# Cross attention on one core: work done once spread over the first pair, and tiles turned behind the probabilities

## The edit

- The load of `xT` is issued ahead of that of `wout_heads`.
- TensorE runs 7 matmuls of 512 columns on a cleared tile before the first real one, and 7 more before `QM` (`keep_warm`); their results are not read.
- `VW1` to `VW3`, `XG`, `KT01`, `V0`, `V1`, and the split of `Wout`, move from the prologue into the first pair's body. `G1` and `G2` move behind the first `MsT` and `KT2`. The copies out of `CA0` and `CA1` move from VectorE to ScalarE, with their banks.
- In every pair that has a next one, TensorE turns the tiles of unit 1 (`turn_tiles(at, 1)`) after `turn_probs(unit(at, 2))` instead of before it. The turning of the third attention's probabilities (`turn_probs3`) moves into the last weighing of the pair before, and its copy moves up.
- In the last pair, unit 1 is weighed before the second output projection, its tiles are turned within it, and the copy of the tiles stands ahead of the exponentials of unit 2.

```diff
-    return (end * ["hsT0"] + ["PV0"] + end * ["out0"] + front * ["KT2"] + end * ["out1"] + ["PV1"]
-            + front * ["KT01"] + front * ["MsT"] + ["PV2", "PV3"])
...
-RING_A = Ring(["k2T", "G0", "G1", "G2", "QM", "MT", "QT01", "V0", "V1", "XG"],
-              of_a(0, 1), of_a(1, 1), of_a(1, 0), ["P3T"])
-RING_D = Ring(["v2T", "VW0", "VW1", "CA0", "VW2", "VW3", "CA1", "MsT", "KT2", "KT01"],
-              of_d(0, 1), of_d(1, 1), of_d(1, 0), ["out0", "out1"])
+    out1 = end * ["out1"]
+    return (end * ["hsT0"] + ["PV0"] + end * ["out0"]
+            + (["KT2"] + out1 + ["PV1", "KT01", "MsT"] if front else ["PV1"] + out1)
+            + ["PV2", "PV3"])
+
+
+RING_A = Ring(["k2T", "G0", "CA0", "CA1", "QM", "MT", "G1", "QT01", "G2"],
+              ["XGa", "V0a", "V1a"] + of_a(0, 1), of_a(1, 1), of_a(1, 0), ["P3T"])
+RING_D = Ring(["v2T", "VW0", "MsT", "KT2"],
+              ["VW1", "KT01a", "PV0", "VW2", "VW3"] + of_d(0, 1)[1:], of_d(1, 1), of_d(1, 0),
+              ["out0", "out1"])
+FIRST = At(0, 0, 0, "first")
...
             sp.dma_start(wv_ca[:], Wv_ca).then_inc(loaded_wv_ca, 16)
+            load_xT(0)
             sp.dma_start(wout_heads[:], Wout_heads).then_inc(loaded_wh, 16)
-            load_xT(0)
             load_ctx(0)
...
-            sp.wait_ge(a_filled, RING_A.no("prologue", "XG")[0] + 1)
+            sp.wait_ge(a_filled, RING_A.no(FIRST, "XGa")[0] + 1)
...
-            sp.wait_ge(d_drained, RING_D.no("prologue", "VW3")[0] + 1)
+            sp.wait_ge(d_drained, RING_D.no(FIRST, "VW3")[0] + 1)
...
+            pool.wait_ge(m_step, 9)
             low_weight(wk, wk_r, CP - 1, 1)
+            pool.wait_ge(placed, 1)
             low_weight(wv, wv_r, CP - 1, 2)
-            low_weight(wout, wout_r, XC - 1, 3)
...
                     low(at, ctxT, ctxT_r, CTX_SPLIT, ctx_split)
+                    if at.kind == "first":
+                        low_weight(wout, wout_r, XC - 1, 3)
                     stack_m(at)
...
+            def ca_rows_out(n):
+
+                src = piece("prologue", f"CA{n}")
+                copy(ca_rows[:, 8 * n:8 * n + 8, :],
+                     src.bitcast(BF16).rearrange("p (b q) -> p b q", b=8)).then_inc(a_drained, 1)
+
             setup("k2T")
             setup("G0")
-            setup("G1")
+            act.wait_ge(loaded_xT, 16)
+            copy(xT_r[0][:], xT[:]).then_inc(x_split, 1)
             act.wait_ge(loaded_wq, 16)
             copy(wq_r[:, 0:XC], wq[:]).then_inc(wq_split, 1)
-            setup("G2")
-            act.wait_ge(loaded_xT, 16)
-            copy(xT_r[0][:], xT[:]).then_inc(x_split, 1)
+            ca_rows_out(0)
+            ca_rows_out(1)
+            front("prologue", "QM")
+            front("prologue", "MT")
             act.wait_ge(loaded_ctx, 16)
             copy(ctxT_r[0][:], ctxT[:]).then_inc(ctx_split, 1)
-            front("prologue", "QM")
             act.wait_ge(zeroed, 1)
             act.wait_ge(loaded_wk, 16)
             high_weight(wk, wk_r, CP - 1)
-            front("prologue", "MT")
             act.wait_ge(loaded_wv, 16)
             high_weight(wv, wv_r, CP - 1)
+            setup("G1")
             front("prologue", "QT01")
-            values(piece("prologue", "V0"), 0, 0)
-            values(piece("prologue", "V1"), 0, 1)
-            front("prologue", "XG")
-            act.wait_ge(loaded_wout, 16)
-            high_weight(wout, wout_r, XC - 1)
+            setup("G2")
+
+            def first_part(at):
+
+                exps_turned(unit(at, 0))
+                front(at, "XGa")
+                copy_tiles(at, 0)
+                exps_turned(unit(at, 1))
+                values(piece(at, "V0a"), 0, 0)
+                high_x(at)
+                values(piece(at, "V1a"), 0, 1)
+                high_ctx(at)
+                act.wait_ge(loaded_wout, 16)
+                high_weight(wout, wout_r, XC - 1)
...
+            def later_part(at):
+                more = at.kind != "last"
                 if more:
                     high_x(at)
-                if not first:
-                    values_before(at, 0)
-                    values_before(at, 1)
+                values_before(at, 0)
+                values_before(at, 1)
+                copy_probs3(at)
                 if more:
                     high_ctx(at)
                 exps_turned(unit(at, 0))
-                if not first:
-                    high_hidden(at, 0)
-                    copy_probs3(at)
+                high_hidden(at, 0)
                 copy_tiles(at, 0)
-                if not first:
-                    high_hidden(at, 1)
+                high_hidden(at, 1)
                 exps_turned(unit(at, 1))
+
+            def body(at):
+                more = at.kind != "last"
+                if at.kind == "first":
+                    first_part(at)
+                else:
+                    later_part(at)
+                if not more:
+                    copy_tiles(at, 1)
                 exps(unit(at, 2), 0, KEYS)
-                copy_tiles(at, 1)
-                if more:
+                if more:
+                    copy_tiles(at, 1)
                     front(at, "QM")
                 copy_turned(unit(at, 2))
...
+            v.memset(ca_less[:].bitcast(U32), 0).then_inc(cleared, 1)
             v.memset(scores3[:], 0.0)
             v.memset(bias_row[:, :, T:], 0.0).then_inc(bias_made, 1)
             v.memset(bias_row[:, :, 0:T], 1.0).then_inc(bias_made, 1)
             v.memset(ca_now[:].bitcast(U32), 0)
-            v.memset(ca_less[:].bitcast(U32), 0)
             v.memset(ca_stack[:, :, :, T * len(CA_PART):], 0.0).then_inc(ca_split, 1)
...
             extra_values()
+            low_x()
+            low_wq()
+            dve.wait_ge(a_drained, RING_A.no("prologue", "CA1")[0] + 1)
+            pick_ca(0)
+            stack_m()
             values_out(0)
-            low_wq()
-            values_out(1)
-            low_x()
-            ca_rows_out(piece("prologue", "CA0"), 0).then_inc(d_drained, 1)
-            dve.wait_ge(d_drained, RING_D.no("prologue", "CA0")[0] + 1)
-            pick_ca(0)
-            values_out(2)
-            stack_m()
-            values_out(3)
-            ca_rows_out(piece("prologue", "CA1"), 1).then_inc(d_drained, 1)
+            front("prologue", "MsT")
             low_ctx()
-            front("prologue", "MsT")
             maxima(0, S)
-            split_max(At(0, 0, 0, "first"), 0)
+            split_max(FIRST, 0)
+            place(FIRST, 0)
             front("prologue", "KT2")
-            place(At(0, 0, 0, "first"), 0)
-            front("prologue", "KT01")
...
@@ -988,9 +1007,14 @@
                 if not first:
                     low_hidden(at, 0)
                 split_max(at, 1)
-                if more:
+                if first:
+                    values_out(1)
+                elif more:
                     norm(at, 0)
                 place(at, 1)
+                if first:
+                    front(at, "KT01a")
+                    norm(at, 0)
                 if not first:
                     low_hidden(at, 1)
                 if not more:
@@ -998,12 +1022,19 @@
                 over_heads(at, 0)
                 if not first:
                     finish(at, 0, 1 - at.par)
-                if more:
+                if first:
+                    values_out(2)
+                elif more:
                     front(at, "KT2")
                 maxima(unit(at, 2), KEYS)
-                if not first:
+                if first:
+                    values_out(3)
+                    front(at, "KT2")
+                if more and not first:
                     finish(at, 1, 1 - at.par)
                 norm(at, 1)
+                if not more:
+                    finish(at, 1, 1 - at.par)
                 over_heads(at, 1)
                 softmax3_start(at)
                 maxima(unit(at, 3), KEYS)
...
-            def values_out(n):
-
-                dst = fill_d("prologue", f"VW{n}")
+            def values_out(n, chunks=range(NC)):
+
+                at = "prologue" if n == 0 else FIRST
+                dst = fill_d(at, f"VW{n}") if chunks[0] == 0 else bank_d[RING_D.no(at, f"VW{n}")[1]]
                 pe.wait_ge(loaded_wh, 16)
                 pe.wait_ge(bias_made, 2)
                 got_d("prologue", "v2T")
-                for c in range(NC):
+                for c in chunks:
                     rows = KC if c < NC - 1 else BIAS_ROW + 1
                     last = mm(dst[:, 0:HID],
                               v2_blocks[0:rows, c, 4 * n:4 * n + 4, :].rearrange("p b n -> p (b n)"),
                               wout_heads[0:rows, c, :], start=c == 0, stop=c == NC - 1)
-                last.then_inc(d_filled, 1)
+                if chunks[-1] == NC - 1:
+                    last.then_inc(d_filled, 1)
             def turn_ca(n):
                 pe.wait_ge(ca_split, 4 + len(CA_PART))
-                dst = fill_d("prologue", f"CA{n}")
```

(182 more changed lines are left out.)

## The program it belongs to

```python
indices = np.linspace(0, CROSS_ATTENTION_DIM - 1, unet_size).astype(np.int64)
query = hidden_states @ Wq          # hidden_states (16, 128, 320), Wq (320, 320)
keyt = enc @ Wk                     # enc = context without its last 4 tokens (16, 124, 192)
valt = enc @ Wv
hs = _mha(query, keyt, valt)        # 8 heads of 40
ca_q1 = jnp.einsum('btc,th->bch', ca, Wq_ca)[:, indices, :]   # ca = the last 4 tokens
ca_hs1 = _mha(ca_q1, residual, residual)                      # residual = hidden_states
ca_q2 = ca_hs1 @ Wq
ca_k2 = ca @ Wk_ca
ca_v2 = ca @ Wv_ca
ca_hs2 = _mha(ca_q2, ca_k2, ca_v2)
out = (hs + ca_hs2) @ Wout + b_out + residual
```

## The kernel as it stood

| | before |
|---|---|
| time, median of 3 runs | 245.96 us |
| profiled execution, its own time | 246.47 us |
| its span, first to last instruction | 244.7 us |
| TensorE matmul (PE) busy | 220.2 us, 90% |
| weight load (PEld) busy | 192.6 us, 79% |
| VectorE (DVE) busy | 172.4 us, 70% |
| ScalarE (ACT) busy | 134.3 us, 55% |
| GpSimd (POOL) busy | 56.6 us, 23% |
| TensorE's mean granted clock | 0.972 |
| chain that ended last | PE 65%, DVE 14%, ACT 12%, issue 4% |

### Profiler output for the unedited kernel

How to read it: one execution, slowest core, us unless ns; L and a number is a source line. 1 busy time by engine, 2 the same in 40 slices (tenths; PEclk the granted TensorE clock), 3 DMA queues, 4 the chain that set the end, 5 groups by cost and what they waited for, 6 DMA issues and landing times.

```text
span 244.7 us, 5757 instructions
## 1 busy us (share of the span) xinstructions
PE 220.2 (90%) x1802; PEld 192.6 (79%) x1802; DVE 172.4 (70%) x496; ACT 134.3 (55%) x456; POOL 56.6 (23%) x147
## 2 busy tenths in 40 slices
PE   2997694789999999999999999999999999999783
PEld 2975692569977997799779978898889887987682
DVE  2337887448795878587868877697859785878542
ACT  2384016175657474748473866387446845664760
POOL 6302307203320333031403060216012600210010
PEclk9999977599999999999999999999999999999999
DMA  7952038994004400251014200520062002000001
GB/s 174 285 176 67 5 120 224 198 198 148 3 1 125 131 25 0 74 154 52 1 55 159 60 0 31 184 60 0 27 188 60 0 27 80 0 0 29 27 3 54
DMA packets 11773, 19.60 MB, mean 80 GB/s; under 512 B 1438, under 2 KB 7934, under 8 KB 11758
## 3 DMA queue, kind: packets, MB, share of 16 engines
q1 hardware_dynamic: 11199, 18.27, 26.9%
q10 hardware_dynamic: 558, 1.14, 1.9%
HBM read 14.16 MB, written 2.62 MB: 69 GB/s over the span
## 4 chain that ended last, share of the span: by engine, by line
PE 65%; DVE 14%; ACT 12%; issue 4%; POOL 2%; DMA 1%; DVEq 0%; SPq 0%; POOLq 0%; ACTq 0%
PE bank_a L1064 11%; PE bank_d L1259 11%; ACT probs L639 9%; PE scores L1216 6%; PE turned L1059 5%; PE bank_d L1064 5%; PE bank_a L1146 4%; PE bank_d L1059 4%; PE scores L1188 3%; PE bank_d L1111 3%; PE bank_d L1312 2%; PE scores L1059 2%; DVE neg_max L825 2%; DVE k_last L812 2%; PE turned L1204 2%
## 5 line engine op out<-in xcount | busy, mean ns | idle before, releaser
L639 ACT ACTIVATE probs<-scores,neg_max 128x124 f32<-128x124 f32 x128 | 44.6, 375 | 10.2 <-DVE neg_max L825 10.2
L825 DVE TENSOR_REDUCE neg_max<-scores 128x4 f32<-128x512 f32 (+1 forms) x64 | 41.4, 677 | 6.2 <-PE scores L1216 4.0
L628 ACT ACTIVATE probsT<-turned 128x512 f32<-128x512 f32 x32 | 17.4, 594 | 28.8 <-PE turned L1204 28.8
L1259 PE MATMUL bank_d<-v_sb,probsT 124*128 124x40 f32 x256 | 30.6, 278 | 0.0
L1259 PEld LDWEIGHTS bank_d<-v_sb,probsT 124*128 124x128 f32 x256 | 30.4, 192 | 0.0
L1064 PE MATMUL bank_a<-xT_r,wq_r 128*120 128x256 f32 (+1 forms) x192 | 26.7, 288 | 1.6 <-DVE xT_r L764 1.6
L639 ACT ACTIVATION_READ_ACCUMULATOR probs<-scores,neg_max 128x1 f32 x128 | 27.9, 218 | 0.0
L1064 PEld LDWEIGHTS bank_a<-xT_r,wq_r 128*120 128x120 f32 (+1 forms) x192 | 23.5, 179 | 3.3 <-issue 3.1
L544 ACT ACTIVATE probsT<-turned 124x512 f32<-124x512 f32 x32 | 17.5, 597 | 12.9 <-PE turned L1059 12.9
L1216 PE MATMUL scores<-k_blocks,qT 120*128 120x372 f32 (+2 forms) x96 | 24.6, 394 | 0.0
L1312 PE MATMUL bank_d<-wout_r,hsT_r 128*128 128x320 f32 x128 | 22.9, 319 | 1.0 <-DVE hsT_r L923 1.0
(11 more groups left out here) (130 smaller groups left out, 417.0 us busy)
## 6 DMA issues: line engine op xcount, KB each, us to landing
xT<-in_x_cols SPq DMA_DIRECT2D x8, 384.0 KB, 4.1
x_h<-in_x_heads SPq DMA_DIRECT2D x8, 360.0 KB, 3.6
x_sb<-in_x SPq DMA_DIRECT2D x8, 320.0 KB, 3.2
vw_stack<-vw_part SPq DMA_DIRECT2D x16, 160.0 KB, 6.2
out<-out_sb SPq DMA_DIRECT2D x16, 160.0 KB, 1.8
ctxT<-in_ctx_cols SPq DMA_DIRECT2D x8, 256.0 KB, 4.1
wq<-in_Wq ACTq DMA_DIRECT2D x1, 528.0 KB, 10.4
wqT<-in_WqT ACTq DMA_DIRECT2D x1, 506.2 KB, 7.0
```

The lines of the kernel that those rows point to most:

```text
L628: nc.scalar.activation(probsT[:, 4 * half:4 * half + 4, :], turned[half].rearrange("k (h q) -> k h q", h=4), ACT.Exp) \
L639: last = nc.scalar.activation(probs[:, h, 0:keys], scores[half][:, k * keys:(k + 1) * keys], ACT.Exp, bias=neg_max[:, h:h + 1], accum_out= ...
L825: v.tensor_reduce(neg_max[:, 4 * half:4 * half + 4], scores[half][:, 0:4 * keys].rearrange("q (h k) -> q h k", h=4), AX.X, ALU.max, negate ...
L1259: last = mm(dst[:, h * D:(h + 1) * D], probsT[0:keys, h, :], v_sb[0:keys, at.par, b, h * D:(h + 1) * D], start=True, stop=True)
```

## On the chip

Change in run time: -2.7%.

| | before | after |
|---|---|---|
| time, median | 245.73 us (4 runs, 245.5 to 246.05) | 239.12 us (4 runs, 237.71 to 240.04) |
| ratio, with its 95% interval | | 0.9725 [0.9674, 0.9777] |
| profiled execution, its own time | 246.47 us | 237.71 us |
| its span | 244.7 us | 235.8 us |
| PE / DVE / ACT busy | 220.2 / 172.4 / 134.3 us | 219.3 / 167.8 / 136.3 us |

The kernel is 6.6 us faster, which is clear of noise.

The account below looks back on a forecast made before the run. TensorE was taken to bound the looped pairs, with room ahead of them and in one wait per pair. Savings of 8.5 (prologue and first body) + 2.0 (looped pairs) + 1.2 (last pair) = 11.7 us gave 234.3 us, range 230 to 239.5.

Parts of the forecast that it names:

- the three terms of the sum: Whole kernel: savings of 8.5 us in prologue and first body, 2.0 in the looped pairs, 1.2 in the last pair.
- Prologue and first body: Up to the first body's end: 4.5 us of hole, 2.5 clock, 2 faster start and earlier QM, less 0.5 waits: 8.5.
- The hole of the first body: First body, 38 to 46 us, TensorE busy 3.47 of 8: moved products fill it, saving 4.5 us of idle time.
- The seven dummies run in its wait for the first load: Prologue: TensorE starts slow (first output-weight products 3.46 us, later 1.81); dummies fill its wait; faster start and earlier QM, 2 us.
- Looped pairs: Turning tiles behind the probabilities covers ScalarE's copy: six times 0.45 is 2.7 us, minus 0.7 for waits elsewhere: 2.0.
- Last pair: Last pair: turning tiles waits 1.48 us for ScalarE's copy; covering that wait saves 1.2 us.
- The stores of the stack: Second pair: the output stack's stores come late, costing 3 us; claimed only in the case for a slower kernel.
- strongest way to the other side: Denser first body chains queues, TensorE idles at half clock, 10 us; late stack stores, 3 us: 247.5 us; slower 0.04.

## Review

### Why the prediction had the way right and the size too large

The main cause of the gain is that TensorE's waits go: those of the prologue and the first body, with the half clock behind them, which put it 9.4 us ahead at the end of the first body, and one wait in each looped pair, 3.4 us in all. The main cause of the gain being 6.6 us and not the forecast 11.7 (from 246.0 to 234.3) is a new wait: SyncE issues 16 transfers for the output stack in 10.54 us, the load of the third pair's x stands behind them, and TensorE waits 3.06 us for it and then runs 3.4 us at half speed. With the loads of x and context put ahead of the 16 transfers, and nothing else changed, the kernel took 234.33 us. That this is also the forecast figure is luck: in the traces the three terms of the sum were missed by 0.9 too little, 1.4 too little and 1.0 us too much, which nearly cancel.

- **Prologue and first body, forecast 8.5 us.** At the end of the first body the kernel after is 9.4 us ahead (55.95 against 65.32). The forecast start of the first body, 27, was 26.80; of `QM`, 16, was 16.87. Splitting x and Wq first in the old kernel gave 2.0 us. Loading x earlier, which the forecast also counted on, brought nothing that shows: with that load put back behind `wout_heads`, `QM` started at 16.00 in the one run. The dummy matmuls ahead of `QM` are worth 1.5 us at the start of the first body in the one trace without them.
- **The hole of the first body, which the prediction gave to the moved products.** Here its mechanism was off, though the start of the first body was right. Moving only the split of Wout out of the old prologue gave 2.9 us, with no matmul moved. So much of the hole (TensorE busy for 3.47 us from 38 to 46) came from ScalarE copying Wout ahead of the exponentials and GpSimd making its low part ahead of the context's; the two were moved together, so the run does not part them. From the start of the first body to that of the second pair the kernel before took 30.1 us, with Wout's split alone moved 25.4, and the whole change with x's load put ahead of the 16 transfers 30.5. An estimate from these three traces is that the moved products cost about 5 us in the first body, against about 6 us that they and the shorter waits save ahead of it (from `QM` to its start the lead grows from 3.4 to 9.7 us). Their move was not run alone, so their share stays open.
- **"The seven dummies run in its wait for the first load", so TensorE starts fast.** This step failed for the first seven in two of three traces: the products behind them took 2.63 us, and 2.61 to 2.64 us in the five traces without dummies. In the third trace, that of the run with x's load put back, they took 1.61 us. The second seven work: without them TensorE was idle for 2.49 us, and `QM` took 2.05 us instead of 1.20. By the Trainium skill (TensorE: Matmul & The Clock Gate, "Wait — 56ns, not 53.3ns?") matmuls of 512 columns start 426.7 ns apart at 1.2 GHz and about 216 ns apart at 2.4; the trace agrees for the dummies, 7 in 3.17 us, with 1.2 GHz, though the record of the granted clock says full speed.
- **Looped pairs, forecast 2.0 us.** They gave 3.4 us: 0.56 for each of six, where the forecast took 0.45 and then 0.7 off for waits elsewhere. No such wait came up. With the swap of the two turnings alone, in the old kernel, a pair took 24.58 us, against 24.68 for the whole change and 25.24 before.
- **Last pair, forecast 1.2 us.** It gave 0.2. The wait of 1.48 us went, but the copy of the tiles now stands ahead of the exponentials and waits for the weighing, so they begin 3.46 instead of 2.70 us after the scores, and TensorE waits 0.73 us for them.
- **The stores of the stack, left out of the sum.** This is the step of the prediction that failed. It named the stack only in its strongest way to the other side, as 3 us for stores that come late, and the sum had nothing for it. (That way's 247.5 us is also 0.2 more than 234.3 with its 10 and 3 us.) What came late was not the stack but the load behind it. Before the change the same order cost nothing visible: x was issued at 48.86 and landed at 56.8, the second pair began at 66.57, and no wait for it shows. The change moves TensorE up by 9.4 us, but the 16 issues wait for the last stack product, `VW3`, which it moves back into the first body (issues from 37.98 to 48.8 before, from 41.55 to 52.1 after). The two move towards each other by 9.4 and 3.3 us. By the second pair's second scores the kernel has lost 4.1 us of its lead in the profiled execution; the order put right gave 4.8 us in the medians. The matmul that waits first had itself been moved ahead by the change (the turning of the third attention's probabilities); what that adds was not tried.

The medians of the parts, each from its own kernel, come to 2.0 + 2.9 + 1.8 + 4.7 - 4.8 = 6.6 us, the measured gain. The parts need not add up, the moved products and the last pair are not among them, and the 1.8 us of the dummies are within the scatter of the times, so the match is partly chance, not a proof. The range of 230 to 239.5 held the time, close to its upper end.

### What to carry to other kernels

When work is moved so that the main engine runs ahead, list what its next stage loads, and find each load's place in its issuing queue and what that queue waits for; a queue that was early enough before can turn up late, as here. Sixteen transfers in a row cost their issue time in that queue, here 0.66 us each, so issue the load that the next stage needs ahead of them. When a hole shows an engine waiting for another, look first at what once-only work stands ahead of the awaited piece there: moving only the split of Wout left the order of the matmuls as it was and gave 2.9 us.

### What the runs showed of the hardware

- TensorE ran at half rate while the record of its granted clock said 1.00: the dummies from 1.20 us on took 0.45 us each, and `QM` took 2.05 us instead of 1.20 after 2.49 us of idle time at 15 to 17 us.
- Its rate in the first microseconds differs between executions: the same 12 products took 1.61 us in one and 2.63 us in two others, each with the same seven dummies ahead of them.
- Behind the new wait its clock fell to 1.2 GHz. From 58 to 70 us the mean clock was 0.86 after a wait of 3.06 us, and 0.72 after waits of 3.8 and 5.6 us.
- Issuing took 10.54 to 11.72 us for the 16 transfers of 160 KB. The Trainium skill (DMA: Bandwidth & Descriptors, Issuing engines are not separate DMA queues) calls the sequencer's time to initiate a DMA usually small relative to the DMA itself. For one of these transfers the trace agrees, 0.66 us of issue beside a median landing of 4.3 us; but the issue times of sixteen in a row add up, and the next load was issued only behind their 10.54 us.
- A load of 384 KB landed 5.4 to 9.1 us after its issue behind those transfers (the third pair's x in seven traces), and 3.2 us after it ahead of them.
